# Layer one of the attention opened two tiles at a time: first tiles loaded and normalised alone, vectors loaded as rows and turned, edge cells made later

**Profile.** One profiled execution on the slowest core, in us unless ns is written; L12 is line 12 of the kernel. 1 busy time (PEld: TensorE's weight loads), 2 busy tenths in 40 slices (PEclk: granted clock), 3 DMA queues, 4 the chain that ended last, 5 costly groups with the idle time before them and its releaser, 6 DMA issues.

```text
span 2699.9 us, 29597 instructions
## 1 busy us (share of the span) xinstructions
PE 2270.6 (84%) x10300; PEld 1293.1 (48%) x10300; DVE 1451.2 (54%) x3903; ACT 740.1 (27%) x1837; POOL 1038.3 (38%) x886
## 2 busy tenths in 40 slices
PE   3999989997799999999999778887887778888543
PEld 2656656665344444444765554444444434544200
DVE  3765675455576500001335257676776777767764
ACT  1355231211110001000446223433334333333222
POOL 0046877771111100000000025565655555556675
PEclk9999989999899999999999888887888888888755
DMA  9944145449666530432013338888888888888998
GB/s 301 276 101 130 2 110 114 106 101 218 197 185 187 153 75 0 115 102 80 1 25 103 91 117 292 302 311 300 318 304 300 318 298 312 302 294 311 338 367 322
DMA packets 242915, 531.73 MB, mean 197 GB/s; under 512 B 103774, under 2 KB 105173, under 8 KB 238611
## 3 DMA queue, kind: packets, MB, share of 16 engines
q0 software_dynamic: 170032, 379.99, 43.4%
q1 hardware_dynamic: 64413, 144.24, 17.9%
q10 hardware_dynamic: 8330, 5.71, 0.7%
HBM read 493.10 MB, written 48.92 MB: 201 GB/s over the span
## 4 chain that ended last, share of the span: by engine, by line
PE 69%; DVE 13%; issue 6%; DMA 5%; another core or an unknown queue 2%; POOL 2%; ACT 2%; SPq 0%; POOLq 0%; DVEq 0%; ACTq 0%
PE bank L1147 13%; PE bank L1461 5%; PE bank L1124 5%; PE bank L1469 4%; PE bank L1478 4%; PE bank L980 4%; PE bank L991 4%; PE bank L1353 3%; PE bank L748 3%; PE bank L650 3%; PE bank L671 3%; PE bank L1134 2%; PE bank L658 2%; DMA stage<-xn_d 2%
## 5 line engine op out<-in xcount | busy, mean ns | idle before, releaser
L1322 POOL DMA_INDIRECT qv<-in_L_ffn_rows,qv x162 | 164.8, 1017 | 806.4 <-DVE qv L1733 674.0
L1616 ACT ACTIVATE stage<-stage,qv 128x32 f32<-128x32 f32 x640 | 203.0, 320 | 488.2 <-issue 172.7
L310 POOL DMA_INDIRECT adj<-e_cnt,e_idx x80 | 165.0, 2063 | 213.9 <-issue 186.1
L1461 PEld LDWEIGHTS bank<-stage,big 128*128 128x128 f32 x1280 | 186.2, 215 | 106.3 <-issue 76.8
L1461 PE MATMUL bank<-stage,big 128*128 128x125 f32 x1280 | 199.8, 305 | 27.9 <-ACT stage L1583 25.3
L1322 POOL DMA_INDIRECT big<-in_L_ffn_rows,qv x160 | 162.5, 1016 | 132.0 <-PE bank L1478 91.4
L1322 POOL DMA_INDIRECT ring_more<-in_L_ffn_rows,qv x159 | 162.7, 1024 | 124.7 <-PE bank L1478 81.0
L310 POOL DMA_INDIRECT adj_b<-e_cnt,e_idx x80 | 166.9, 2087 | 50.8 <-issue 33.1
L1322 POOL DMA_INDIRECT h<-in_L_ffn_rows,qv x159 | 160.9, 1012 | 50.6 <-issue 45.7
L1147 PE MATMUL bank<-big,wreg 125*125 125x512 f32 x400 | 172.0, 592 | 0.0
L1147 PE MATMUL bank<-big,qv 125*125 125x512 f32 x400 | 171.8, 592 | 0.0
(11 more groups left out here) (259 smaller groups left out, 4128.0 us busy)
## 6 DMA issues: line engine op xcount, KB each, us to landing
wreg<-in_L_gnn_basis SPq DMA_DIRECT2D x30, 1024.0 KB, 5.5
stage<-in_L_gnn_basis POOLq DMA_DIRECT2D x45, 512.0 KB, 4.5
big<-in_L_mix_W SPq DMA_DIRECT2D x4, 4096.0 KB
adj<-adj_b POOLq DMA_DIRECT2D x9, 1328.1 KB, 25.0
adj<-wreg SPq DMA_DIRECT2D x5, 2187.5 KB
adj_b<-wreg SPq DMA_DIRECT2D x5, 2187.5 KB
wreg<-adj SPq DMA_DIRECT2D x10, 1093.8 KB
qv<-adj SPq DMA_DIRECT2D x10, 1093.8 KB
```

The source lines that it names most:

```text
L310: nc.gpsimd.indirect_dma_start(out=(adj, adj_b)[g % 2], out_offset=bass.IndirectOffsetOnAxis(ap=e_idx[:, g:g + 1], axis=0), in_=e_cnt[:, g ...
L1322: nc.gpsimd.indirect_dma_start(out=ring[place(t, s)], out_offset=None, in_=a["L0_ffn_rows"], in_offset=bass.IndirectOffsetOnAxis(ap=slots_ ...
L1461: mm = nc.tensor.matmul(psum[F_BANKS[n % 2]][:, 0:P], w1_sb[:, k, 128 * n:128 * n + 128], y1_t[:, k, :], start=(k == 0), stop=(k == KC - 1))
L1616: nc.scalar.activation(wsel[:, s % DRING, :], mask, ACT.Relu, scale=inner[:, s:s + 1]).then_inc(p_diag, 1)
```

**Timings so far.**

| what | value |
|---|---|
| median of 3 runs (lowest to highest) | 2705.72 us (2701.98 to 2709.95) |
| profiled execution | 2701.72 us, span 2699.9 us |
| TensorE (PE) busy | 2270.6 us, 84% of the span |
| VectorE (DVE) busy | 1451.2 us, 54% |
| DMA, mean over the span | 197 GB/s, 531.73 MB |
| first q matmul (L650) starts | 45.02 us |
| first merge (L382) on VectorE starts | 73.16 us |
| first adding of edges (L310) on GpSimd | 168.7 us |
| GpSimd's sums of the two arrays (L317) | issued from 603.05 us |
| PE idle ahead of the first graph layer (L1101) | 30.56 us, until 690.38 us |
| granted PE clock, 0 to 110 us | 1.00 |

**Task.**

```python
xn = layernorm(x)                                   # x: 1250 x 512, f32
gnn = two relational graph layers over xn           # 20000 edges, 2 relations, weights mixed from 30 bases
for i in range(2):                                  # mix: two Performer layers on xn
    y = layernorm(x_, ln1_g[i], ln1_b[i])
    q, k, v = y @ Wq[i] + bq[i], y @ Wk[i] + bk[i], y @ Wv[i] + bv[i]     # 8 heads of 64
    qp, kp = softmax_kernel(q, proj[i], True), softmax_kernel(k, proj[i], False)   # 256 features
    x_ = x_ + linear_attention(qp, kp, v) @ Wo[i] + bo[i]
    y = layernorm(x_, ln2_g[i], ln2_b[i])
    x_ = x_ + gelu(y @ W1[i] + b1[i]) @ W2[i] + b2[i]
x = x + gnn + x_
return x + product_key_memory(layernorm(x))         # top-8 keys of 8 heads, gathered rows
```

**Change tried.** Tiles 0 and 1 of x are loaded first and alone, the other eight behind the weights. The first LayerNorm and the second one derived from it run in three parts of 2, 2 and 6 tiles, the last two between the k copies of pairs 0 and 1. The small vectors are loaded as rows of 128 and turned by one TensorE transpose, in place of loads with one element per partition. The cells are computed after the first two tiles are ready, and turned after the second k product of pair 0. The zeroing is issued ahead of the store of `xn_d`.

```diff
--- before.py
+++ after.py
@@ -226,7 +226,7 @@
         s_sum = sem("copies_added")
         s_ln = sem("ln0_step")
         s_xnw = sem("xn_written")
-        s_att = sem("att_loaded")
+        s_att = sem("vectors_and_att_loaded")
         s_h = sem("h_stored_and_loaded")
         s_q = sem("q_stored_and_loaded")
 
@@ -274,7 +274,8 @@
             return n + RSQ
         NEWTON = 3
         RSQ = 2 + 4 * NEWTON
-        LN0_DONE = 3 * TILES + RSQ
+        LN0 = ((0, 2), (2, 2), (4, TILES - 4))
+        LN0_DONE = 3 * TILES + len(LN0) * RSQ
 
 
         def setup_pool():
@@ -318,30 +319,69 @@
 
         def setup_sp(sp):
             for rows in ROWS:
-                sp.dma_start(h[rows, :, :], tok(a["x"])[rows, :, :]).then_inc(s_xin, 16)
+                sp.dma_start(h[rows, 0:2, :], tok(a["x"])[rows, 0:2, :]).then_inc(s_xin, 16)
             for n, name in enumerate(("src", "dst", "edge_type_2")):
                 sp.dma_start(e_raw[:, n, :], a[name].rearrange("(p g) -> p g", p=P)).then_inc(s_edge, 16)
             attn_loads_sp(sp, 0)
+            sp.wait_ge(s_xin, 32)
+            for rows in ROWS:
+                sp.dma_start(h[rows, 2:TILES, :], tok(a["x"])[rows, 2:TILES, :]).then_inc(s_xin, 16)
             sp.wait_ge(s_cellsb, 2)
             sp.dma_start(cells_t[0:128, :], cell_ts[:, 0, :]).then_inc(s_cellw, 16)
             sp.dma_start(cells_t[128:GROUPS, :], cell_ts[0:GROUPS - 128, 1, :]).then_inc(s_cellw, 16)
             sp.wait_ge(s_cellw, 32)
             sp.dma_start(cellb[:, :, 0:CHUNK * P], cells_t.rearrange("g p -> (g p)").partition_broadcast(128).rearrange("q (c w) -> q c w", c=PAIRS)).then_inc(s_cellb, 16)
-            sp.wait_ge(s_ln, LN0_DONE)
-            for rows in ROWS:
-                sp.dma_start(tok(xn_d)[rows, :, :], h[rows, :, :]).then_inc(s_xnw, 16)
             sp.wait_ge(s_const, 7)
             for n in range(5):
                 for rows, count in zip(ROWS, (112, P - 112)):
                     for zero in (adj_zero, adj_b_zero):
                         sp.dma_start(zero[n][rows, :, :], zbuf[rows, :].unsqueeze(1).to_broadcast([count, 4, CELLS // (20 * P)])).then_inc(s_adjz, 16)
+            sp.wait_ge(s_ln, LN0_DONE)
+            for rows in ROWS:
+                sp.dma_start(tok(xn_d)[rows, :, :], h[rows, :, :]).then_inc(s_xnw, 16)
             sp.wait_ge(s_adjz, 5 * 64)
             wo_load_sp(sp, 0)
 
+        def first_stats_dve(dve, part):
+
+            c0, w = LN0[part]
+            n = 3 * c0 + part * RSQ
+            dve.wait_ge(s_xin, 64 if part else 32)
+            for t in range(c0, c0 + w):
+                nc.vector.bn_stats(st6[:, t, :], h[:, t, :]).then_inc(s_ln, 1)
+            dve.wait_ge(s_ln, n + w)
+            for t in range(c0, c0 + w):
+                nc.vector.bn_aggr(mv[:, t, :], st6[:, t, :]).then_inc(s_ln, 1)
+            dve.wait_ge(s_ln, n + 2 * w)
+
+        def first_norm_dve(dve, part):
+
+            c0, w = LN0[part]
+            n = 3 * c0 + part * RSQ
+            rsqrt(dve, s_ln, n + 2 * w, mv[:, c0:c0 + w, 1], c0, w)
+            dve.wait_ge(s_ln, n + 2 * w + RSQ)
+            for t in range(c0, c0 + w):
+                nc.vector.tensor_scalar(h[:, t, :], h[:, t, :], mv[:, t, 0:1], rs[:, 0, t:t + 1], ALU.subtract, ALU.mult).then_inc(s_ln, 1)
+            dve.wait_ge(s_ln, n + 3 * w + RSQ)
+
+        def second_norm_dve(dve, part):
+
+            c0, w = LN0[part]
+            n = part * (3 + RSQ)
+            nc.vector.tensor_tensor(rs[:, 2, c0:c0 + w], rs[:, 0, c0:c0 + w], rs[:, 0, c0:c0 + w], ALU.mult).then_inc(m["stat"], 1)
+            nc.vector.memset(mv[:, c0:c0 + w, 0:1].rearrange("p t o -> p (t o)"), 0.0).then_inc(m["stat"], 1)
+            dve.wait_ge(m["stat"], n + 2)
+            nc.vector.tensor_tensor(mv[:, c0:c0 + w, 1], mv[:, c0:c0 + w, 1], rs[:, 2, c0:c0 + w], ALU.mult).then_inc(m["stat"], 1)
+            dve.wait_ge(m["stat"], n + 3)
+            rsqrt(dve, m["stat"], n + 3, mv[:, c0:c0 + w, 1], c0, w)
+            dve.wait_ge(m["stat"], n + 3 + RSQ)
+
         def setup_dve(dve):
-            dve.wait_ge(s_xin, 32)
-            for t in range(TILES):
-                nc.vector.bn_stats(st6[:, t, :], h[:, t, :]).then_inc(s_ln, 1)
+            first_stats_dve(dve, 0)
+            first_norm_dve(dve, 0)
+            second_norm_dve(dve, 0)
+
+        def cells_dve(dve):
             dve.wait_ge(s_edge, 48)
             nc.vector.tensor_copy(e_f, e_raw).then_inc(s_cell, 1)
             dve.wait_ge(s_cell, 1)
@@ -361,18 +401,11 @@
             nc.vector.tensor_tensor(e_f[:, 1, :], e_f[:, 1, :], e_f[:, 2, :], ALU.subtract).then_inc(s_cell, 1)
             dve.wait_ge(s_cell, 9)
             nc.vector.scalar_tensor_tensor(cell, e_f[:, 1, :], float(COLT * P * P - P), e_f[:, 0, :], ALU.mult, ALU.add).then_inc(s_cell, 1)
-            dve.wait_ge(s_cellp, 1)
-            nc.vector.tensor_copy(cell_ts[:, 0, :], psum[0][:, 0:P]).then_inc(s_cellsb, 1)
-            nc.vector.tensor_copy(cell_ts[0:GROUPS - 128, 1, :], psum[0][0:GROUPS - 128, 128:128 + P]).then_inc(s_cellsb, 1)
-
-            dve.wait_ge(s_ln, TILES)
-            for t in range(TILES):
-                nc.vector.bn_aggr(mv[:, t, :], st6[:, t, :]).then_inc(s_ln, 1)
-            dve.wait_ge(s_ln, 2 * TILES)
-            rsqrt(dve, s_ln, 2 * TILES, mv[:, :, 1], 0, TILES)
-            dve.wait_ge(s_ln, 2 * TILES + RSQ)
-            for t in range(TILES):
-                nc.vector.tensor_scalar(h[:, t, :], h[:, t, :], mv[:, t, 0:1], rs[:, 0, t:t + 1], ALU.subtract, ALU.mult).then_inc(s_ln, 1)
+
+        def cells_turned_dve(dve):
+            dve.wait_ge(s_cellp, 2)
+            nc.vector.tensor_copy(cell_ts[:, 0, :], psum[6][:, 0:P]).then_inc(s_cellsb, 1)
+            nc.vector.tensor_copy(cell_ts[0:GROUPS - 128, 1, :], psum[6][0:GROUPS - 128, 128:128 + P]).then_inc(s_cellsb, 1)
 
         def merge_dve(dve, i, first, count):
 
@@ -397,16 +430,15 @@
             dve.wait_ge(s_idx, 4 * i + 3)
             nc.vector.tensor_tensor(e_idx[:, some], trash[:, some], cell[:, some], ALU.add).then_inc(s_idx, 1)
 
-        def setup_pe(pe):
-            pe.wait_ge(s_const, CONSTS)
+        def cells_pe(pe):
             pe.wait_ge(s_cell, 10)
-            nc.tensor.transpose(psum[0][:, 0:P], cell[:, 0:128], ident[0:P, 0:P])
-            nc.tensor.transpose(psum[0][0:GROUPS - 128, 128:128 + P], cell[:, 128:GROUPS], ident[0:P, 0:P]).then_inc(s_cellp, 1)
-
-
-
-
-        ADDS = dict(w=13 * 16, pj=32, pjT=1, pjS=4, stat=3 + RSQ, z=TILES, yT_pe=KC * PAIRS, yT=KC * PAIRS, q_pe=KC * PAIRS,
+            nc.tensor.transpose(psum[6][:, 0:P], cell[:, 0:128], ident[0:P, 0:P])
+            nc.tensor.transpose(psum[6][0:GROUPS - 128, 128:128 + P], cell[:, 128:GROUPS], ident[0:P, 0:P]).then_inc(s_cellp, 1)
+
+
+
+
+        ADDS = dict(w=13 * 16, pj=32, pjT=1, pjS=4, stat=3 * (3 + RSQ), z=TILES, yT_pe=KC * PAIRS, yT=KC * PAIRS, q_pe=KC * PAIRS,
                     sq=2 * KC * PAIRS, k=KC * PAIRS, k_pe=KC * PAIRS, v_pe=TILES, v=TILES, dg_mm=PAIRS, dgc=PAIRS, dg_pe=PAIRS, dg=2 * PAIRS,
                     kd_pe=4 * TILES, kmx=4 * TILES, kd=4 * TILES, gmx=5, gmx_pe=2, kx=2 * TILES, kf=2 * TILES, ctx_pe=4, cT=2, cTa=2, cT_pe=4, ctx=4,
                     qd_pe=4 * TILES, qm=4 * TILES, qn=4 * TILES, qx=4 * TILES, qT_pe=4 * TILES, qT=4 * TILES, o_pe=2 * TILES,
@@ -444,11 +476,22 @@
             sp.dma_start(wreg[:, 3, :].rearrange("p (k n) -> p k n", k=KC), a["L0_mix_Wo"][l].rearrange("(k p) n -> p k n", p=128)).then_inc(m["w"], 16)
 
         def attn_loads_sp(sp, l):
+            for s in range(2):
+                sp.dma_start(proj_st[:, :, 64 * s:64 * s + 64], a["L0_mix_proj"][l].rearrange("(k p) d -> p k d", p=128)).then_inc(m["pj"], 16)
             for n, name in enumerate(("Wq", "Wk", "Wv")):
                 sp.dma_start(wreg[:, n, :].rearrange("p (k n) -> p k n", k=KC),
                              a["L0_mix_" + name][l].rearrange("(k p) n -> p k n", p=128)).then_inc(m["w"], 16)
-            for s in range(2):
-                sp.dma_start(proj_st[:, :, 64 * s:64 * s + 64], a["L0_mix_proj"][l].rearrange("(k p) d -> p k d", p=128)).then_inc(m["pj"], 16)
+
+        vec_st = stage[0:24 + HC, 3024:3152]
+
+        def vector_rows(queue):
+            row = 0
+            for name in ("ln1_g", "ln1_b", "ln2_g", "ln2_b", "bq", "bk", "b1"):
+                count = HC if name == "b1" else KC
+                queue.dma_start(vec_st[row:row + count, :], a["L0_mix_" + name][0].rearrange("(k p) -> k p", p=128)).then_inc(s_att, 16)
+                row += count
+            for b, name in ((b_v, "bv"), (b_o, "bo")):
+                queue.dma_start(b, a["L0_mix_" + name][0].partition_broadcast(P)).then_inc(m["w"], 16)
 
         def attn_vectors(queue, l):
             for c, name in ((c_g1, "ln1_g"), (c_b1, "ln1_b"), (c_bq, "bq"), (c_bk, "bk"), (c_g2, "ln2_g"), (c_b2, "ln2_b"), (c_h1, "b1")):
@@ -457,7 +500,8 @@
```

(50 more changed lines are left out.)

**After the run.** New time over old: 1.0035, so close to no change.

The changed kernel takes 2709.49 us (median of 42 runs, 2692.84 to 2719.2); the kernel before took 2699.4 us beside it (42 runs). The ratio is 1.0035, 95% interval 1.0023 to 1.0046: slower by about 0.35%, some 9 us. The 42 runs of the kernel before spread over 30 us, those of the changed kernel over 26. The profiled execution took 2709.88 us, span 2708.1 us.

What follows compares the result with a forecast made beforehand. Bound first by a serial opening, later by VectorE's merges waiting for the broadcast: first q matmul 24 us earlier, merges about 8, net about 5 us at pair 1's end, passing the join; 2700.5 us, range 2690 to 2709.

Steps and rivals of the forecast that it cites:

- the first q matmul 24 us earlier: Opening: the first q matmul near 21 us instead of 45.02, with little of that gain surviving.
- The small-vector work: Opening, after two tiles of x at about 5 us: small vector work until about 16 us.
- the term of the sum that was mis-sized: Opening: the weights landed near 18 us, ahead of the first q matmul near 21.
- 3.3 forecast: Pair 1: second normalisation of the last six tiles falls between the merges, 3.3 us.
- 5 us earlier: End of pair 1: net about 5 us gained, with pairs 2 to 5 unchanged.
- This structure, with VectorE and the broadcast taking the gain: Pairs 0 and 1: TensorE waits for VectorE, VectorE for the broadcast near 65 us; merges about 8 us earlier.
- The step that failed in kind: Join at 690 us: zeroing issued ahead of the 2.5 MB store, so adding of edges starts 3 to 6 us earlier.
- the gain passes: Join at 690 us, where adjacency sums crowd out basis loads: the gain of about 5 us gets through.
- The strongest way to the other side: Opening: weights or other x tiles late, cells turned near 40, broadcast at 73 or later, 2711 us; slower given 0.15.
- its last step: End of the strongest way to the other side: added 3.3 us and stretched sums bring the kernel to 2711 us.

**Why the prediction was wrong.**

**The main cause.** The forecast was 5 us faster than before; measured was 0.35% slower. The change makes the list of cells late, and with it the adding of edges on GpSimd; this, not layer one's opening, costs the 0.35%. The broadcast of the cells was issued at 44.9 us instead of 31.6. With it moved the zeroing queued behind it. The adding of edges moved from 168.7 to 172.9, the end of the adding from 598.8 to 610.9, the sums from 603.0 to 616.6, and the third tile of the first graph layer from 712.1 to 725.4. What the graph layer waited for the normalised x grew from 22.6 and 20.6 us to 16.0 and 46.8. With only the cells made early, while the weights are still on their way, the changed kernel took 0.9996 of the time before (interval 0.9973 to 1.0018), and the two waits were 21.9 and 21.4 us. With GpSimd alone held back there by 15.7 us the ratio was 1.0027 (1.0009 to 1.0046) and the waits 16.4 and 44.9 us; held back by 10.1 us in the kernel before, it gave 1.0031 (1.0010 to 1.0052) with nothing else changed. The rival, that the 4.2 us lost by the end of pair 1 are what is passed on, fails: the changed kernel with the normalisation moved out of the merges ended pair 1 at 93.8 us, within 0.4 us of the one with early cells, and still took 1.0042 (1.0028 to 1.0057).

**The share of the late start alone.** The kernel with early cells and GpSimd held back starts its adding at 172.5 us, as the changed kernel does (172.9), but ends it at 605.7 and not 610.9, and starts the adjacency product at 819.6 and not 826.5. Its store of the normalised x was over before the adding began (the DMA engines were 2% busy from 165 to 170 us). In the changed kernel they are still 72% busy at the start of the adding, and its first 24 steps took 62.6 us instead of 56.6. So by the positions some 8 of the 14.6 us at the join come with the late start, and about 5 us of the late end come with the store, which the change itself moved there. The times (1.0027 and 1.0035) are too close to tell the two apart.

**Where the early start went.** The prediction had the first q matmul 24 us earlier. It came 15.0 us earlier, at 29.97. The small-vector work was as forecast (VectorE was done by 17 us), but the weights landed at 27.9 and not near 18. That is the term of the sum that was mis-sized, by 10 us. The forecast gave no reason for 18; in the trace the last weights, issued at 5.5 us, landed when nearly everything had (the DMA engines were 106% busy until 25 us, 64% from 25 to 28). The 15.0 us were used up like this: pair 0 took 32.3 us instead of 24.1 (the first eight q matmuls 3.67 us where later ones took 1.85, and VectorE's normalising ahead of its k copies), which leaves 6.9 us at the start of pair 1; there the normalising of six tiles (5.7 us) and the rest of the wait for the broadcast (2.1 us) turn that into a loss of 0.9 at the first merge; the second normalisation among the merges adds 3.2 us, against 3.3 forecast. Pair 1 thus ends 4.2 us later instead of 5 us earlier. This structure, with VectorE and the broadcast taking the gain, was as predicted; its sum was off by the late weights.

**The step that failed in kind** is the one about the join: that the adding of edges would start 3 to 6 us earlier, because the zeroing no longer waits for the store, "and the gain passes". The exchange of zeroing and store did buy about 9 us (with the store put back ahead of the zeroing the adding starts at 182.3 instead of 172.9), but the broadcast ahead of both had lost 13.2. The prediction carried the late cells only to the merges and not on to what stands behind them in the same queue. It also had a gain in the adding pass through to the end. It does not: the store of the normalised x now runs beside the first adds (24 steps in 63 us instead of 57), and the 8 MB of MLP weights, issued at 242 us, hold the adding up at another step. After 32 steps the changed kernel is 14 us behind. The exchange by itself, in the kernel before, took 1.0013 (0.9995 to 1.0031), no gain. Whoever moves one transfer in a queue has to follow everything that stands behind it.

**Why the join costs this much.** From the first sum to the third turn the DMA engines are busy for 87% of their time: 23.1 MB at a mean of 212 GB/s in 109 us before. Bases, root weights and normalised x must get through beside the sums; a base took 20.2 us from issue to landing there, against a median of 5.5 over the kernel. The Trainium skill, "DMA: Bandwidth & Descriptors", section "Queues, rings and completion order", says that each DMA engine takes turns between the queues that have work for it, a packet at a time; the trace agrees in so far as both queues moved data all through that stretch: GpSimd's queue, with the sums and eight of the smaller base loads, took 68.7% of the engines' time, and SP's 18.4%. The turns themselves no run here shows. Moving the sums later leaves the engines at 29% from 600 to 620 us and puts the same load behind it. In six of the eight kernels the third turn comes 107 to 110 us after the first sum, wherever the sums start. Beyond some point the price seems to level off. With the store put back ahead of the zeroing the sums start at 623 us and the root weights are asked for at 635 instead of 660 us; there the third turn comes 101 us after the first sum, and the ratio stays 1.0035. That more bases are in before the sums start is the likely reason, not a tested one.

**The rest of the forecast.** The strongest way to the other side named the late weights, the cells turned near 40, the broadcast landing at 73 or later and stretched sums, and gave 2711 us. Measured were 42.4 for the copies, 74.0 for the landing and 2709.5 us. It should have had more than 0.15 of the chance. But its last step is not what happened: the join did not stretch (108.8 us from the first sum to the third turn, 109.1 before), it came later. That its time is within 2 us is in part luck.

**What stays open.** The adjacency product starts 14.6 us later in the profiled executions, and the times differ by 9 to 10 us. The lag is still 14.3 us where the kernel before is at 1594 us, and 6.9 us where it is at 2173, in the product-key memory, which the change does not touch. From the start of the product to the end the eight profiled executions took 1881.6 to 1900.9 us with the same code there, the kernel before 1888.0 and the changed one 1881.6; so what seems to come back lies within the spread of one execution. For the same reason a position of one execution cannot be read to a few us: the zeroing of the kernel before ended at 167.7 us in one execution and at 160.2 in another. That a head start of 12 us in the adding shrinks to 2 by its end, while a hold of 10 us costs 8, is measured, but the asymmetry is explained only in part.
